# A hybrid Mamba, mixture-of-experts and attention kernel on eight cores: the first stage with its decays in PSUM, its convolution on TensorE and its norms' roots on GpSimd

### What is the reference?

```python
x = x + mamba(layernorm(x))      # two layers, 16 states, 256 inner channels
x = x + ffn(layernorm(x))        # 8 experts, the top 2 weighted
x = x + attention(layernorm(x))  # 16 heads of 8, causal with slopes, 256 tokens at a time
x = x + ffn(layernorm(x))

# one Mamba layer
xc, z = split(x @ in_w.T)
conv  = sum(xpad[:, k:k + T] * cw[:, k] for k in range(4)) + cb
u     = silu(conv)
dt, B, C = split(u @ xp_w.T);  dt = softplus(dt @ dt_w.T + dt_b)
h_t   = exp(dt_t * A) * h_{t-1} + (dt_t * u_t) * B_t     # per channel, 16 states
y_t   = sum_n h_t[n] * C_t[n] + u * Dskip
out   = (y * silu(z)) @ out_w.T;   x = layernorm(out) * ln_w + ln_b + x
```

### Which lines change?

Decays are written to three PSUM banks, one state at a time, and the scan of a pair becomes two scans of 512 columns. The carry is multiplied by the first decay on GpSimd and added to the drive's first column; the decay banks hold a zero in that column. The convolution becomes four products per half with the input weights multiplied by each tap (on GpSimd) against shifted columns. Reciprocal roots are one power on GpSimd, in all norms. All low parts of the expert weights are formed on GpSimd. The broadcasts of B, C and of the expert weights' shares take 128 rows (the added ones are zero), and B and C have one bank each. The tables of places follow.

```diff
-            e.wait_ge(self.done, base + s + 1)
-            e.bn_aggr(self.mv[:, s, :], self.st[:, s, :]).then_inc(self.done, 1)
...
-        for step in range(self.NEWTON):
...
+    def power(self, e, call, read=None):
+        e.wait_ge(self.moments, (call + 1) * self.STATS)
+        wait(e, read or self.done, SC * call)
+        e.tensor_scalar(self.r[:], self.mv[:, :, 1], EPS, None, ALU.add).then_inc(self.plus_eps, 1)
+        e.wait_ge(self.plus_eps, call + 1)
+        e.tensor_tensor(self.r[:], self.r[:], self.minus_half.to_broadcast([P, SC]), ALU.pow).then_inc(self.rstd_done, 1)
...
-        PB, PC, Y = banks[0:2], banks[2:4], banks[4]
+        PB, PC, DECAY, Y = banks[0], banks[1], (banks[2], banks[3], banks[5]), banks[4]
...
+        def pool_tap_weights(e, l):
+            e.wait_ge(ld_taps[l], 16)
+            e.wait_ge(ld_win[l], 16)
+            over = w_in[:, l, 0:DI].rearrange("p (o d) -> p o d", o=1).to_broadcast([P, KC, DI])
+            e.tensor_tensor(w_taps[:, l], w_taps[:, l], over, ALU.mult).then_inc(taps_done, 1)
...
+        def pe_conv(e, k, hh):
...
+            for tap in range(KC):
+                at = chunk(k) * C + tap
+                m = e.matmul(s2.bank[:, hh * C:(hh + 1) * C], w_taps[:, layer(k), tap, hh * P:(hh + 1) * P], xT[:, at:at + C],
+                             start=(tap == 0), stop=(tap == KC - 1))
...
-        def dve_conv(e, k, tap):
             for hh in range(H):
...
-                e.scalar_tensor_tensor(cv[:, hh, :], xcp[:, hh, at:at + C], cw[:, layer(k), hh, tap:tap + 1], cv[:, hh, :],
-                                       ALU.mult, ALU.add).then_inc(conv_done, 1)
...
-            wait(e, bcopy_done, g - 1)
-            rep(e, PB[g % 2], 0, k, j).then_inc(repb_done, 1)
+            wait(e, bcopy_done, g)
+            rep(e, PB, 0, k, j).then_inc(repb_done, 1)
 
         def pe_rep_c(e, g):
             k, j = divmod(g, PAIRS)
-            wait(e, cmul_done, g - 1)
-            rep(e, PC[g % 2], NS, k, j).then_inc(repc_done, 1)
+            wait(e, cmul_done, g)
+            rep(e, PC, NS, k, j).then_inc(repc_done, 1)
...
+        def act_decay(e, q):
...
+            wait(e, scan_done, q - 2)
             for hh in range(H):
                 n = (layer(k) * H + hh) * NS + 2 * j + i
-                m = e.activation(decay[:, g % 2, i, hh, 1:], dt[:, k % 2, hh, :], ACT.Exp, scale=aneg[:, n:n + 1])
+                m = e.activation(DECAY[q % 3][:, hh * C + 1:(hh + 1) * C], dt[:, k % 2, hh, 1:], ACT.Exp, scale=aneg[:, n:n + 1])
...
+            if chunk(k):
+                if j == 0:
+                    e.wait_ge(first_decay_done, layer(k) + 1)
+                e.tensor_tensor(carried[:, g % 2], pair[:, :, :, C - 1], first_decay[:, 2 * j:2 * j + 2], ALU.mult).then_inc(carry_done, 1)
...
-            e.tensor_tensor(pair[:, :, :, 1:], over_n, over_h, ALU.mult).then_inc(drive_done, 1)
...
+            if chunk(k):
+                e.wait_ge(carry_done, carries + 1)
+                e.tensor_tensor(pair, over_n, over_h, ALU.mult).then_inc(mult_done, 1)
+                e.wait_ge(mult_done, carries + 1)
+                e.tensor_tensor(pair[:, :, :, 0], pair[:, :, :, 0], carried[:, g % 2], ALU.add).then_inc(drive_done, 1)
+            else:
+                e.tensor_tensor(pair, over_n, over_h, ALU.mult).then_inc(drive_done, 1)
+
+        def dve_scan(e, q):
+            g, i = divmod(q, 2)
+            row_ = state[:, q % NS].rearrange("p h t -> p (h t)")
+            e.wait_ge(exp_done, q + 1)
+            if i == 0:
+                e.wait_ge(drive_done, g + 1)
+            e.tensor_tensor_scan(row_, DECAY[q % 3][:], row_, 0.0, ALU.mult, ALU.add).then_inc(scan_done, 1)
...
-        def lo_split(e, p):
+        def pool_lo_split(e, p):
             e.wait_ge(split_hi, p + 1)
-            e.tensor_tensor(WL[:, p, :], raw[:, p % RAW, :], f32(WH[:, p, :]), ALU.subtract).then_inc(lo_done_of(p)[0], 1)
...
+            e.tensor_tensor(WL[:, p, :], raw[:, p % RAW, :], f32(WH[:, p, :]), ALU.subtract).then_inc(split_lo, 1)
...
                 h.run(e, M(k), j - 0.5)
                 if g:
                     pe_nsum(e, g - 1)
-                if g < LAST_G:
-                    if j == PAIRS - 1:
-                        pe_rep_b(e, g + 1)
-                    pe_rep_c(e, g + 1)
-                    if j == PAIRS - 1:
-                        pe_rep_b(e, g + 2)
+                    pe_rep_c(e, g)
                 h.run(e, M(k), j)
+                if j == PAIRS - 1 and g < LAST_G:
+                    pe_rep_b(e, g + 1)
+                    pe_rep_b(e, g + 2)
```

More of the change, by code:

```diff
@@ L32 @@
 PAIRS = NS // 2
-SEG = C + 1
+TAPS = KC * DI
 E_, F_ = 8, 344
@@ L126, in stats @@
     def stats(self, e, call, src):
-        base = call * self.steps
         for s in range(SC):
-            e.bn_stats(self.st[:, s, :], src(s)).then_inc(self.done, 1)
+            e.bn_stats(self.st[:, s, :], src(s)).then_inc(self.moments, 1)
+        wait(e, self.rstd_done, call)
         for s in range(SC):
-            e.wait_ge(self.done, base + s + 1)
-            e.bn_aggr(self.mv[:, s, :], self.st[:, s, :]).then_inc(self.done, 1)
[L133 to L142, removed]
-        for step in range(self.NEWTON):
[L144 to L148, removed]
+            e.wait_ge(self.moments, call * self.STATS + s + 1)
+            e.bn_aggr(self.mv[:, s, :], self.st[:, s, :]).then_inc(self.moments, 1)
+    def power(self, e, call, read=None):
[4 more added lines that the diff above has]
+        e.tensor_tensor(self.r[:], self.r[:], self.minus_half.to_broadcast([P, SC]), ALU.pow).then_inc(self.rstd_done, 1)
     def apply(self, e, call, src, dst):
-        e.wait_ge(self.done, call * self.steps + self.STATS)
+        e.wait_ge(self.rstd_done, call + 1)
         for s in range(SC):
@@ new lines @@
+        ("m", 0): ((0.5, "dve_ln_in", 1), (1.25, "dve_ln_in_out", 1), (5.25, "dve_bc", 1), (6, "dve_dt", 1),),
+        ("m", 1): ((0.5, "dve_yg", 0), (1.25, "dve_post", 0), (2, "dve_stream", 0), (5.25, "dve_bc", 2),
+                   (6, "dve_dt", 2),),
+        ("m", 2): ((0.5, "dve_yg", 1), (1.25, "dve_post", 1), (2, "dve_stream", 1), (5.25, "dve_bc", 3),
+                   (6, "dve_dt", 3),),
+        ("m", 3): ((0.5, "dve_yg", 2), (1.25, "dve_post", 2), (2, "dve_stream", 2), (2.5, "dve_ffn_norm", 0),
+                   (3.5, "dve_ffn_normed", 0), (4.5, "dve_fx", 0), (5, "dve_route_a", 0), (5.5, "dve_route_b", 0),
+                   (7, "dve_cc", 0),),
@@ L245 @@
+        ("a", 0): ((0, "pool_qk", 0, 6), (4, "pool_qk", 0, 7), (5, "pool_bp", 0), (6, "pool_att_norm", 1),
+                   (9, "pool_bp", 1), (10, "pool_qk", 1, 0), (12, "pool_qk", 1, 1), (14, "pool_qk", 1, 2),
+                   (16, "pool_qk", 1, 3), (18, "pool_qk", 1, 4), (20, "pool_qk", 1, 5), (22, "pool_qk", 1, 6),
+                   (24, "pool_qk", 1, 7),),
+        ("a", 1): ((8, "pool_ffn_norm", 2),),
+        ("f", 2): ((3.5, "pool_ffn_norm", 3),),
     },
@@ L257, in run, with build @@
                 self.steps[step](e, *args)
-def build(nc, x, win, params, rows, wdt, wout, wffn, wqk, wv, wp, ident_in, rel, mask, out):
+def build(nc, x, win, taps, params, rows, wdt, wout, wffn, wqk, wv, wp, ident_in, rel, mask, out):
     with ExitStack() as ctx:
@@ L364, in build @@
         ld_x, ld_a, ld_b, ld_att = [sem(f"x{c}_loaded") for c in range(CH)], sem("first_loaded"), sem("rest_loaded"), sem("att_loaded")
+        ld_win, ld_taps = ([sem(f"{n}{l}_loaded") for l in range(L)] for n in ("w_in", "taps"))
         ld_w = [sem(f"ffn_w{p}_loaded") for p in range(FP)]
@@ L367, in build @@
         set_dve, set_act, set_pool = sem("setup_dve"), sem("setup_act"), sem("setup_pool")
-        xT_done, xc_done, tap_done, conv_done, sz_done, u_done = (sem(n) for n in (
-            "xT_done", "xc_done", "tap0_done", "conv_done", "silu_z_done", "u_done"))
+        xT_done, taps_done, sz_done, u_done = (sem(n) for n in (
+            "xT_done", "tap_weights_done", "silu_z_done", "u_done"))
         xp_done, bclo_done, sp_done, dt_done, dtu_done = (sem(n) for n in (
@@ L402, in build @@
         freed = lambda use: FREED[use[0]](*use[1:])
-        s0, s1, s2 = (Scratch(banks[5 + n], sem(f"scratch{n}_full"), freed) for n in range(3))
+        s1, s2 = (Scratch(banks[5 + n], sem(f"scratch{n}_full"), freed) for n in (1, 2))
         def scratch_of(use):
             name, n = use[0], use[1]
-            if name in ("xc", "dt"):
-                return s0
-            if name in ("xT", "z") or (name in ("fx", "ct") and n != CH) or use in (("ax", 0), ("ao", 1)):
+            if name in ("xT", "z", "dt") or (name in ("fx", "ct") and n != CH) or use in (("ax", 0), ("ao", 1)):
                 return s1
@@ L447, in pe_in @@
-        def pe_in(e, k):
-            s0.claim(e, ("xc", k))
-            s1.claim(e, ("z", k))
-            for bank, first in ((s0, 0), (s1, DI)):
-                for hh in range(H):
```

(121 more changed lines are left out.)

268 lines of the change are left out of this document (134 added, 134 removed).

### Where does the old version spend its time?

One profiled execution on the slowest core, in us unless ns is written; L12 is line 12 of the kernel. 1 busy time (PEld: TensorE's weight loads), 2 busy tenths in 40 slices (PEclk: granted clock), 3 DMA queues, 4 the chain that ended last, 5 costly groups with the idle time before them and its releaser, 6 DMA issues. The chain is left out here.

```text
span 507.8 us, 6090 instructions; the slowest of 8 cores (490.6 to 507.8 us)
## 1 busy us (share of the span) xinstructions
PE 389.7 (77%) x1968; PEld 265.3 (52%) x1968; DVE 350.8 (69%) x725; ACT 244.4 (48%) x541; POOL 200.9 (40%) x145
## 2 busy tenths in 40 slices
PE   4715854586668635965699699799999999989996
PEld 3602422332333212423598588466556656778895
DVE  4279987999698989995766746544547555568552
ACT  1752835474447450542247654555455454524442
POOL 1091816266715791592464635311000000224444
PEclk9956978598969985788599989755557555989998
DMA  8001110100000000002200000000000000000000
GB/s 182 13 27 37 32 31 0 62 1 0 1 0 1 1 0 0 0 16 77 74 21 2 2 0 1 0 1 1 1 1 1 1 1 2 2 0 1 2 12 10
DMA packets 4306, 7.84 MB, mean 15 GB/s; under 512 B 425, under 2 KB 1961, under 8 KB 4274
## 3 DMA queue, kind: packets, MB, share of 16 engines
q1 hardware_dynamic: 4274, 7.45, 5.3%
HBM read 7.18 MB, written 0.26 MB: 15 GB/s over the span
## 5 line engine op out<-in xcount | busy, mean ns | idle before, releaser
L556 PE MATMUL bank<-state_c,ident 128*128 128x512 f32 x128 | 77.6, 731 | 56.2 <-DVE state_c L611 56.2
L873 POOL TENSOR_TENSOR hidden_lo<-hidden,hidden_hi 128x512 fp32r<-128x512 f32 x44 | 56.7, 1291 | 159.2 <-ACT hidden_hi L852 159.2
L596 POOL TENSOR_TENSOR drive_then_state<-dtu,b_rows 128x1024 f32<-128x1024 f32 x32 | 90.7, 2841 | 58.9 <-ACT b_rows L566 57.4
L602 DVE TENSOR_TENSOR_SCAN drive_then_state<-decay,drive_then_state 128x1028 f32<-128x1028 f32 x32 | 87.2, 2724 | 7.2 <-POOL drive_then_state L596 4.0
L556 PEld LDWEIGHTS bank<-state_c,ident 128*128 128x128 f32 x128 | 26.1, 225 | 80.1 <-DVE state_c L611 61.9
L577 ACT ACTIVATE decay<-dt,a_neg 128x256 f32<-128x256 f32 x128 | 54.8, 498 | 10.6 <-DVE drive_then_state L602 8.4
L789 PE MATMUL bank<-ffn_xT_hi,ffn_w_hi 128*128 128x256 f32 x176 | 58.4, 332 | 0.0
L864 DVE TENSOR_TENSOR silu_gate<-silu_gate,bank 128x512 f32<-128x512 f32 x44 | 30.2, 686 | 38.8 <-ACT silu_gate L847 38.6
L852 ACT ACTIVATE hidden_hi<-hidden 128x512 fp32r<-128x512 f32 x44 | 27.8, 631 | 59.4 <-PE bank L808 40.3
L791 PE MATMUL bank<-ffn_xT_lo,ffn_w_hi 128*128 128x256 f32 x176 | 51.7, 294 | 0.0
L790 PE MATMUL bank<-ffn_xT_hi,ffn_w_lo 128*128 128x256 f32 x176 | 51.7, 294 | 0.0
(11 more groups left out here) (191 smaller groups left out, 748.2 us busy)
## 6 DMA issues: line engine op xcount, KB each, us to landing
ffn_w_raw<-in_wffn SPq DMA_DIRECT2D x11, 384.0 KB, 3.3
w_in<-in_win SPq DMA_DIRECT2D x2, 256.0 KB, 3.9
probs<-in_wqk SPq DMA_DIRECT2D x1, 512.0 KB, 3.8
row_params<-in_rows SPq DMA_DIRECT2D x1, 396.0 KB
stream<-in_x SPq DMA_DIRECT2D x2, 128.0 KB, 3.9
w_out<-in_wout SPq DMA_DIRECT2D x1, 256.0 KB
probs<-in_rel SPq DMA_DIRECT2D x1, 256.0 KB, 3.8
ffn_w_raw<-in_wp SPq DMA_DIRECT2D x1, 256.0 KB, 2.6
```

The lines of the kernel that those rows point to most:

```text
L556: m = e.matmul(Y[:], ident[:], hc[:, g % 2, i, :], start=(j == 0 and i == 0), stop=(j == PAIRS - 1 and i == 1))
L596: e.tensor_tensor(pair[:, :, :, 1:], over_n, over_h, ALU.mult).then_inc(drive_done, 1)
L602: e.tensor_tensor_scan(pair, decay[:, g % 2].rearrange("p n h t -> p (n h t)"), pair, 0.0, ALU.mult, ALU.add)\
L873: e.tensor_tensor(hl[:, g % 2, :], hf[:, g % 3, :], f32(hh_[:, g % 2, :]), ALU.subtract).then_inc(lo_done, 1)
```

### How long did it take before?

| what | value |
|---|---|
| time, median of 3 runs | 506.24 us (500.77 to 508.83) |
| span of the profiled execution, slowest of 8 cores | 507.8 us (cores 490.6 to 507.8) |
| time of that execution among the three | 508.83 us |
| mean granted clock, die 0 and die 1 | 0.802 and 0.792 |
| busy: PE, DVE, ACT, POOL | 389.7, 350.8, 244.4, 200.9 us |
| first scan, last scan start | 28.4 and 226.1 us |

### What was predicted before the run?

VectorE was taken to set the pace in the first stage: its relief, less some 6 us for a loop, cuts 204 to about 164 us. The head's 2 us and later norms about cancel, giving 466 us, range 442 to 488.

### What happened to the run time?

Faster: a run takes 5.5% less time than it did.

The changed kernel took 480.31 us (median of 4 runs, 474.2 to 494.28) against 505.59 us before (median of 4): the ratio is 0.945, with a 95% interval of 0.929 to 0.962, so some 28 us less. The first stage, which was rebuilt, is not shorter.

The account below looks back on a forecast made before the run.

Parts of the forecast that it names:

- 40 us from the first stage: First stage, up to the expert stage: predicted to fall from 204 us to about 164 us.
- The floor of VectorE: First stage: VectorE needs at least one scan and one C product per pair; busy time falls from 184 to about 138 us.
- the turn-taking of scans and drives: First stage: VectorE's scans and GpSimd's drives alternate in SBUF; decays in PSUM free the scans, saving 13.6 us.
- the taps: First stage: the convolution's tap work leaves VectorE, saving some 10 us of its 12.5 within the stage.
- the splits: First stage: forming low parts of expert weights leaves VectorE, saving 9.8 us.
- the Newton steps: First stage: the small steps for the norms' reciprocal roots leave VectorE, saving an estimated 15 us.
- The 20 us in which it idled I leave: First stage: VectorE's 20 us of idle time was taken to stay as before, apart from some 6 us for a new loop.
- the 145 us that the prediction allowed it: First stage: GpSimd gets more work but, at 2.36 us a drive, stays below 145 us busy.
- The start: Head, before the first scan: a broadcast load and a product ahead of it add 2 us.
- The loop with one bank for C: First stage: each pair's C product waits for the last pair's product, two sums and a broadcast; adds some 6 us.
- The later norms give back about as much: Norms after the first stage: they save about the 2 us by which the head grows.

### Why was the prediction partly right?

The forecast was 466 us in a range of 442 to 488, faster; measured were 480.31 us, faster, inside the range. The direction holds, the place of the gain does not. The prediction expected 40 us from the first stage, which gave none, and some 2 us from the later norms; the parts behind the first stage gave 29. That the time came out inside the range is luck.

**What caused the result.** The kernel got 25 to 28 us faster, nearly all of it by two small parts of the change that act behind the first stage. With only the norms of attention and of three of four expert tiles moved to GpSimd, the old kernel took 488.7 us (ratio 0.965); with the expert broadcasts over 128 rows as well, 479.7 us (0.945, interval 0.934 to 0.957), which is the changed kernel's 480.3 us (0.945), though the kernel with these two parts alone kept the whole old first stage. The rebuild of the first stage, the largest part, was worth about 1 us in the median span (470.9 us with it, 472.0 without): the first gate product of the expert stage came at 235.2 us (median of the cores) with it and at 232.8 without, and the first expert stage was 3.2 us shorter with it.

**The floor of VectorE: right.** The prediction took off the turn-taking of scans and drives, the taps, the splits and the Newton steps, and came to 138 us busy in place of 184. Measured were 133 to 135. The scans, with decays in PSUM, last 1193 to 1225 ns each, and none is held up, where the scans in SBUF went from 2284 to 4324 ns. VectorE and GpSimd took turns. That is what the Trainium skill has in "SBUF — State Buffer", section "SBUF: two separate sides": a VectorE instruction with two SBUF inputs and a GpSimd instruction that reads SBUF exclude each other for a whole instruction. The trace agrees: before, the longest scan was 2.04 us longer than the shortest, against 2.34 us for an undisturbed drive, and after it, with one input in PSUM, none was.

**"The 20 us in which it idled I leave": this step failed.** The sum let the stage shrink by all that VectorE was relieved of, from 204 to 164 us. VectorE's idle time grew instead, from 20 to 77 us: on core 7 the stage from 28 us to the first gate product lasted 210 us with 133 busy. Its scans waited 42 us for GpSimd's drives and its products 14 us for TensorE. For the waits for drives the cause is in good part order, not work: GpSimd was busy for 117 us, as before (121), and below the 145 us that the prediction allowed it. But seven of its eleven splits of expert weights waited for ScalarE, 32 us in all, and stood ahead of the next drive; ScalarE in turn waited for scans. With the same eleven splits one or two pairs later in GpSimd's order the kernel took 452.9 us (ratio 0.901, interval 0.890 to 0.911), and the first gate product came at 208 to 213 us on six of the eight cores. So the relief that the sum counted was there, some 25 us of it were lost to this order, and more remains in waits that were not tried one by one. The start was mis-sized too: it was given 2 us, and the first scan came 4.3 us later in the median of the cores (32.1 against 27.8 us).

**The loop with one bank for C: the mechanism was right, its size small.** The loop is that a product with C must be done before the one bank can take the next broadcast of C. The prediction gave it 6 us; products waited 14 to 16 us for these broadcasts. With a second bank for C, taken from the decays, the kernel took 507.1 us, as the decays then waited 119.5 us for scans in place of 42.

**"The later norms give back about as much" (2 us): mis-sized, the term that carried much of the result.** Attention fell from 101.5 to 90.1 us on the median core and from 107.9 to 91.4 on the slowest. Before, while TensorE ran at 2.4 GHz in attention, a norm's 12 small steps on VectorE were followed by a stretch in which it was busy for only 3.2 of 4 us, and then the granted clock was at 1.2 GHz: for some 3 us on two cores, 13 to 20 us on five and about 40 us on one. With only the norms and their places changed, the same 4 us were filled, the clock stayed up, and attention took 90.1 or 90.2 us on all eight. So this part of the change takes the fall away. That the gap itself sets off the fall is argued from the order in time and not shown: 34 us after it on core 4 TensorE was busy for 3.27 and 3.13 of 4 us and the clock stayed up, and with the 128-row broadcasts alone one core had the gap in attention (3.21 of 4 us busy) without a fall. The prediction counted the steps by their durations, and put nothing for the clock.

**The rows of the broadcasts: left out of the sum.** A 40-row product in a stream of 128-row ones cost 0.38 us more than one of 128 rows with the same 256 columns, at 22 places in an expert stage (priced at one of them). With nothing but the rows changed the second expert stage fell from 78.1 to 70.4 us and the first by 3.0; put back in the changed kernel they cost 7.6 and 3.6 us. The Trainium skill says in "TensorEngine Tiling (Array Packing)", section "Tiling Modes", that changing the tiling mode drains the engine. The trace agrees in kind, with starts 0.21, 0.31 and 0.22 us apart around such a product and 0.12 elsewhere; the runs do not show at how many rows it begins, nor that a change of mode is what costs the time.

### What carries over to other kernels?

When the engine that sets the pace is relieved, list for each other engine what stands in its queue ahead of the work that the pace now hangs on, and what each of these items waits for: 50 us of work taken off VectorE did not shorten the stage at all while eleven splits stood in the wrong places, and moving them brought 25 us. Look for products of few rows among full ones, and pad them with zero rows; four lines were worth some 11 us in the two expert stages. Look at the granted clock behind a chain of small steps that TensorE waits for: taking such norms off VectorE, with their places, was worth 11 us of attention, where the steps of one norm take 2.1 us.

### What was not expected of the hardware?

- A product over 128 rows was cheaper than one over 40 rows between 128-row products: 281 ns against 380 ns in the median of its records on core 4, and 0.38 us by the starts of its neighbours on core 0.
- One short gap (3.2 of 4 us busy) at full clock stood ahead of a granted clock at its lower level for some 20 us on core 4; on two of the eight cores with the same program it was back within some 3 us. What tells these cores apart is open. With the 128-row broadcasts alone, seven of the eight cores had the fall, four of them for only some 3 us, and core 0 had the gap (3.21 of 4 us busy) with the clock at 1.00 throughout.
- In the changed kernel a power on GpSimd over 128x2 elements took 0.71 us, against 2.1 us from the first to the last of the 12 Newton steps on VectorE (385.00 to 387.08 on core 4 before).
